# An audio tower layer on one core: the first expert layer as four 64x64 matmul tiles in place of two 64x128 tiles

**Profiler page.** How to read it: one execution, slowest core, us unless ns; L and a number is a source line. 1 busy time by engine, 2 the same in 40 slices (tenths; PEclk the granted TensorE clock), 3 DMA queues, 4 the chain that set the end, 5 groups by cost and what they waited for, 6 DMA issues and landing times.

```text
span 844.2 us, 8762 instructions
## 1 busy us (share of the span) xinstructions
PE 714.3 (85%) x2950; PEld 267.8 (32%) x2950; DVE 591.4 (70%) x1007; ACT 557.8 (66%) x877; POOL 245.5 (29%) x184
## 2 busy tenths in 40 slices
PE   9898879679879878968987987776657999999997
PEld 5332433333333233334333323323223222222222
DVE  5646967978986797797898679757627555555554
ACT  5858598689778868968977886795731434343432
POOL 8002500650460264065046016416512101011010
PEclk9959979999997999999999799997958999999999
DMA  2100000000000000000000000000000000000001
GB/s 69 30 2 0 1 2 1 1 0 3 0 1 2 1 0 1 3 0 1 2 1 0 1 0 1 2 0 0 1 4 0 26 26 13 26 22 16 25 14 37
DMA packets 12213, 7.06 MB, mean 8 GB/s; under 512 B 3005, under 2 KB 11493, under 8 KB 12165
## 3 DMA queue, kind: packets, MB, share of 16 engines
q1 hardware_dynamic: 11093, 5.71, 2.5%
q0 software_dynamic: 768, 0.69, 0.3%
q10 hardware_dynamic: 304, 0.07, 0.0%
HBM read 2.27 MB, written 4.19 MB: 8 GB/s over the span
## 4 chain that ended last, share of the span: by engine, by line
PE 40%; DVE 27%; ACT 26%; issue 4%; POOL 2%; DVEq 0%; POOLq 0%
PE TB L705 9%; PE TB L771 7%; PE QB L984 7%; DVE Z L1039 5%; DVE HH L1120 4%; PE QB L778 4%; PE TB L778 3%; ACT U L456 3%; DVE NN L1172 3%; PE TB L696 3%; DVE NC_ L1130 2%; ACT UF L464 2%; DVE M L1113 2%; DVE AT L1055 2%; ACT UF L466 2%
## 5 line engine op out<-in xcount | busy, mean ns | idle before, releaser
L705 PE MATMUL TB<-U,w2T 128*128 128x512 f32 x448 | 230.1, 660 | 49.6 <-ACT U L456 48.2
L456 ACT ACTIVATE U<-Z 128x512 f32<-128x512 f32 x192 | 114.4, 628 | 71.6 <-DVE Z L1039 71.3
L1039 DVE TENSOR_TENSOR Z<-TB,A 128x512 f32<-128x512 f32 x224 | 142.2, 681 | 23.3 <-PE TB L705 23.0
L677 ACT ACTIVATE A<-TB,bn_t 128x512 f32<-128x512 f32 x114 | 72.2, 684 | 124.1 <-PE TB L771 124.0
L705 PEld LDWEIGHTS TB<-U,w2T 128*128 128x128 f32 x448 | 89.0, 208 | 178.2 <-issue 88.0
L367 POOL TENSOR_TENSOR RSL<-HR,RSL 128x512 f32<-128x512 f32 x16 | 23.3, 1473 | 241.6 <-ACT RSL L555 241.6
L771 PE MATMUL TB<-XN,fw 64*128 64x512 f32 x256 | 73.6, 652 | 3.6 <-ACT A L474 2.7
L1327 DVE SCALAR_TENSOR_TENSOR Z<-TB,t_neg,AT 128x512 f32<-128x512 f32 x56 | 39.5, 746 | 47.0 <-PE TB L778 47.0
L428 POOL TENSOR_TENSOR SQ<-HH,LF_UT 128x512 f32<-128x512 f32 x16 | 21.6, 1352 | 171.4 <-DVE XC_IS L1336 155.4
L1327 DVE SCALAR_TENSOR_TENSOR Z<-QB,t_neg,AT 128x512 f32<-128x512 f32 x58 | 40.9, 746 | 34.1 <-PE QB L778 34.1
L984 PE MATMUL QB<-Z,fwo 128*64 128x512 f32 x118 | 63.2, 617 | 0.5 <-DVE Z L1327 0.5
(11 more groups left out here) (227 smaller groups left out, 1240.6 us busy)
## 6 DMA issues: line engine op xcount, KB each, us to landing
result<-V SPq DMA_DIRECT2D x32, 128.0 KB, 1.8
XN<-in_ffn_v SPq DMA_DIRECT2D x2, 256.0 KB, 4.9
XN<-in_ffn_g SPq DMA_DIRECT2D x2, 256.0 KB, 6.5
X<-in_x SPq DMA_DIRECT2D x8, 32.0 KB
fw<-in_ffn_W POOLq DMA_DIRECT2D x2, 128.0 KB, 2.9
fw<-in_ffn_W POOLq DMA_DIRECT2D x2, 64.0 KB, 2.6
fwo<-in_ffn_Wo POOLq DMA_DIRECT2D x2, 64.0 KB, 2.4
fwo_sw<-in_ffn_Wo POOLq DMA_DIRECT2D x2, 64.0 KB, 2.7
```

Source lines behind the costliest of these rows:

```text
L456: nc.scalar.activation(U3[:, 2 * j:2 * j + 2, 1:UW], Z3[:, 2 * j:2 * j + 2, :], ACT.Relu)\
L677: nc.scalar.activation(H1[t % 2][:, k, :], TB[k][:, :], ACT.Relu, bias=bn_t[:, 0, t % EP:t % EP + 1]).then_inc(b["h1"], 1)
L705: pe.matmul(TB[j][:, :], w2T[:, :], U3[:, 2 * j:2 * j + 2, 0:T], start=True, stop=True)\
L1039: nc.vector.tensor_tensor(Z[:, tc(j)], TB[j][:, :], A[:, tc(j)], ALU.add).then_inc(s["mix_add"], 1)
```

**Starting point.**

- three runs, us: 844.11, 845.72, 847.37 (median 845.72)
- span of the profiled execution: 844.2 us, first to last instruction
- its own time: not listed apart from its span
- TensorE busy: 714.3 us, 85%
- VectorE, ScalarE, GpSimd busy: 591.4 us, 557.8 us, 245.5 us
- expert loop, 652 to 836 us: TensorE busy all 184.00 us

**Task.**

```
h = tok(x)                       # two ReLU recurrences of 8 rounds along time, then a sum
h = h + attn(layernorm(h))       # gated linear attention with a running maximum, RMS-normed
h = h + ffn(layernorm(h))        # mixture of 8 experts, softmax router per position
...
feat = mean(x, axis=0);  w = softmax(feat @ Wr + br)
h1 = relu(bn1(x @ W1[e] + b1[e]))       # 64 -> 64, for each expert e
h2 = relu(bn2(h1 @ W2[e] + b2[e]))      # 64 -> 64
y  = sum over e of w[:, e] * (h2 @ Wo[e] + bo[e])
```

**Modification.** The first layer of a step is computed by four matmuls of 64x64 weights (bank k, expert e), in the order (0,0), (1,1), (0,1), (1,0), where two matmuls of 64x128 stood. The semaphore is still counted up twice, at the third and the fourth. In `turn`, on ScalarE and on TensorE, the repeated general pass no longer contains the steps that the first pass runs ahead.

```diff
--- before.py
+++ after.py
@@ -483,8 +483,8 @@
             def turn(it, mix, att, late, plain=False):
                 a, l = it - 1, it - 2
                 gm, ga, gl = (it - G, a - G, l - G) if plain else (it, a, l)
-                last = isinstance(it, int) and it == G
-                last_late = isinstance(it, int) and it == G + 1
+                last = it == G and not plain
+                last_late = it == G + 1 and not plain
                 if plain:
                     settle(act, it, mix, att, late)
                 if mix:
@@ -766,11 +766,14 @@
                 mm.then_inc(s["fin_mm"], 1)
 
             def experts_in(t, banks, done):
-                for k in range(2):
-                    F, r = t // EP, k ^ (t // EP % 2)
-                    pe.matmul(banks[k][:, :], fw1[half[r], t % EP, :], XN2[half[r], HC * F:HC * F + HC],
-                              start=True, stop=True)\
-                        .then_inc(done, 1)
+                F = t // EP
+                for i in range(2):
+                    for k in range(2):
+                        r, e = k ^ (F % 2), k ^ i
+                        mm = pe.matmul(banks[k][half[e], :], fw1[half[r], t % EP, D * e:D * e + D],
+                                       XN2[half[r], HC * F:HC * F + HC], start=True, stop=True)
+                        if i == 1:
+                            mm.then_inc(done, 1)
 
             def experts_mid(t, banks, done):
                 for k in range(2):
```

**After the run.** Faster: a run takes 1.1% less time than it did.

| | before | changed |
|---|---|---|
| median, us | 845.62 (4 runs, 844.11 to 847.37) | 835.51 (4 runs, 832.23 to 838.90) |
| ratio | | 0.9886, 95% interval 0.9853 to 0.9918 |
| span of the profiled execution, us | 844.2 | 832.7 (its own time 834.58) |
| from the router's first matmul behind the jump to the end, us | 844.2 - 627.50 = 216.7 | 832.7 - 627.27 = 205.4 |

The forecast was 834.3 in a range of 831.0 to 839.0, faster by over 0.5% with a chance of 0.91. The time lies in the range, and the gain is 10.1 us by the medians, 11.5 by the two spans, where 11.4 was forecast. Experiments 1 and 6 time the split kernel three more times against the kernel before; by those medians the gain is 9.2 to 10.0 us.

What follows compares the result with a forecast made beforehand. TensorE was taken to bound the expert loop. Merging the layers (56 x 0.20 = 11.2 us) plus 0.2 us for the layers run ahead gave 11.4 us, so 845.7 - 11.4 = 834.3 us, range 831.0 to 839.0.

Steps and rivals of the forecast that it cites:

- The bound: Expert loop: TensorE busy for all 184.00 us, a step 3.09 us; its savings shorten the end until another engine is late.
- The merge: First and second layers in the expert loop run as one group: 0.20 us per step, 11.2 us over 56 steps.
- three pieces: Per-step gain: 0.05 us smaller first-layer load, 0.05 second layer's load, 0.09 to 0.10 pause between the layers.
- Twice the instructions: First layer has eight instructions in place of four per step; costed at nothing more.
- the estimate in the prediction: First layer: four more instructions per step in series at 60 cycles each would cost 0.10 us, half the gain.
- Who is late next: Expert loop: no engine replaces TensorE; ScalarE's ReLUs have 0.46 us to spare, VectorE's residual add some 0.9 us.
- The layers run ahead: Two first-layer calls before the loop: 0.2 us saved for both, between 0 and 0.5.
- The repeated pass: Edit inside a branch not taken: costed at nothing; bounds a gain or loss of 2.4 us through the jump.
- (1): Expert loop: groups don't merge, the pause between the layers stays; gain 2.2 us, 843.5 us; chance 0.06.
- (2): Expert loop: half lost, through pause, unhidden loads or serial starts; gain 5.6 us, 840.1 us; chance 0.05.
- (3): First layer: quadrants streaming the same XN2 rows wait for each other; 37 us slower, 883 us; chance 0.03.

Runs made afterwards that it cites:

- Experiments 1 and 6: 1: the change without its repeated-pass edit, 836.50 us; 6: changed kernel retimed, 835.68 and 836.04 us, beside its expert loop in pairs of steps, 820.15 and 824.19 us.
- Experiments 3 and 4: Changed kernel plus one matmul per step between first and second layer: with 64x64 weights (3) 844.48 us, with 128x64 weights (4) 862.75 us.
- experiment 5: Changed kernel with its four first-layer tiles issued bank by bank, so that neighbours share their rows of XN2: 832.12 us, one run.
- experiment 3: Changed kernel plus one matmul of 64x64 weights per step between the first and second layers: 844.48 us, one run.

**Why the prediction was right.**

**The bound.** TensorE alone set the loop's pace, and still does. The stretch behind the jump shrank by 216.7 - 205.4 = 11.3 us; 56 x 0.20 = 11.2 was the sum for it.

**The merge.** L718 was the right row to price it by: its four starts came out in L773 and L781 to the hundredth. Experiments 3 and 4 show that the shape of the neighbour is what decides, which the traces of before and after alone couldn't show, since the split also made loads smaller and groups finer. The Trainium skill ("TensorEngine Tiling (Array Packing)", section Key Properties) says that a change of the tiling mode, and not of the tile, drains TensorE. The traces agree: in these steps the pause shows at every change of shape, 0.16 us with the 64-column load behind it (experiments 3 and 4), and at none within a shape. Of the prediction's three pieces, 0.05, 0.05 and 0.09 to 0.10, the first came out as the 0.04 of the smaller load and the other two together as the 0.16 of the boundary.

**Twice the instructions.** Costed at nothing, rightly: L773 has eight instructions a step, and the two layers together are as long as L718's run of 16. By the estimate in the prediction, the overhead rule of the Trainium skill ("TensorEngine Tiling (Array Packing)", section Performance Considerations) would have cost half of the gain. The traces disagree: the step lost the whole 0.20 us.

**Who is late next.** Nobody in the loop. ScalarE's idle time ahead of its ReLUs, the row that answers to the earlier trace rows, for the window to 821 us, with 110 of its 112 instructions:

```profile
L677 ACT ACTIVATE A<-TB,bn_t 128x512 f32<-128x512 f32 x110 | 69.7, 684 | 111.3 <-PE TB L773 111.3
```

It falls to 111.3 us from 124.0; with the last two it is 112.9 (all 112 of the loop, to 832 us), as forecast. ScalarE's own 69.7 us fit into the shorter stage.

**The layers run ahead.** Forecast 0.2 us for the two calls on the chain. The chain after, answering to the earlier trace rows:

```profile
545.04 1.09 PE QB L725 x4
546.21 0.61 ACT SQ L495
546.91 0.70 DVE XC_IS L1073
547.65 1.98 PE QB L823 x4
551.40 1.09 PE TB L773 x8
552.49 0.67 ACT A L474
```

And two rows of the same chain before, which stand ahead of and behind those of the earlier trace rows:

```profile
544.94 1.69 PE QB L725 x8
552.65 0.67 ACT A L474
```

The first call has left the chain: in its place stand ScalarE's square (L495) and VectorE's copy (L1073), which TensorE now waits for. From L725 to ScalarE's L474 behind the second call it is 552.49 - 545.04 = 7.45 us, before it was 552.65 - 544.94 = 7.71: 0.26 in all, where I took 0.2. Of it 0.14 lie at the first call, where I gave some 0.1 (547.65 - 545.04 = 2.61 to the next TensorE group, before 546.63 + 1.06 - 544.94 = 2.75), and 0.02 in the second call (1.09 in place of 1.11), where I gave 0.04 to 0.1. The other 0.10 lie in the two groups between the calls, which the prediction left out.

**The repeated pass.** Forecast nothing, found nothing: the first layer has 512 instructions in the whole span, twice the 256 of the earlier trace rows, so still no repetition, and the jump in the profiled execution was 2.33 us against 2.42:

```profile
L773 PE MATMUL TB<-XN,fw x512: 589/590/1054, 545.9 to 821.0; 64*64 64x512 f32 x171
```

```profile
624.94 2.33 issue
627.27 0.57 PE QB L945 x2
```

**What was off is the scatter, not the sum.** I took 1.6 us either way from three runs. In this study the runs of before went from 839.9 to 849.8 us, so a single median could have left the range with the mechanism right; that it fell 1.2 us from the forecast is in part luck, and the 11.3 us behind the jump are not. The three rivals don't occur: the pause is gone (1), the second layer's load hides, with only the 0.05 of the first layer's still showing, as forecast (2), and quadrants that share their moving data start together (3, experiment 5).

**What to carry to other kernels.**

Give neighbouring groups on TensorE the same tile shape: a change of shape cost 0.16 us here with the weight load that it laid bare, and a split into twice as many smaller tiles cost nothing. Look for a place in the same trace where the new sequence of shapes already runs, and price the change by its starts rather than by the modelled lengths of single instructions. Where the shape of a group can't change, its order can: four groups of one shape and two of the other in place of twice two and one were worth another 8.7 us in the loop (0.31 for each pair of steps).

**What the runs showed of the hardware that I had not expected.**

- Quadrants keep an order of their own. In experiment 3 the first passes of three later matmuls started at 704.30, ahead of the second pass of an earlier one in another quadrant (704.40). The later matmul of that same quadrant started at 704.51.
- TensorE's jump round 8 repeated groups of work that are never executed costs 2.28 to 4.14 us on the chain. The chain calls it "issue"; the branch instruction itself (COMPARE_BRANCH, in the traces but in no view above) lasts 3.46 to 5.16 us. In the three profiles of the changed kernel, the same program, the wait was 2.33, 2.74 and 4.14: it scatters by nearly 2 us from one execution to the next.
- The part ahead of the jump is the same program in all eleven profiles, but for the tiles of the steps run ahead; it and the jump ended between 622.85 and 631.61 us, while the part behind it repeated within 2 us for the same loop (205.3 to 207.1). Most of what two runs of this kernel differ by lies ahead of the loop. The granted clock at the loop's start, 0.62 in one profile and 1.00 in another, is worth 1.5 us behind the jump.
- The scatter goes with TensorE's mean granted clock. Among the 35 runs of before that were timed beside the experiments, the shortest (839.92 us) had 0.935 and the longest (849.83) 0.919; that is a correlation, and no run here sets the clock by itself.
